# Four products that subtract the row maxima, each on a quarter of the contraction rows

### What does this kernel compute?

```python
def encoder(x, embed, ln1_g, ln1_b, ln2_g, ln2_b, W1, b1, W2, b2):
    h = embed[x]
    h = h + pos_encoding(h.shape[1], h.shape[2])
    scale = 1.0 / jnp.sqrt(jnp.asarray(D, dtype=h.dtype))
    for l in range(L):                      # L = 6, D = 256, DF = 1024
        scores = jnp.einsum('btd,bsd->bts', h, h) * scale
        probs = jax.nn.softmax(scores, axis=-1)
        mha = jnp.einsum('bts,bsd->btd', probs, h)
        h1 = layernorm(h + mha, ln1_g[l], ln1_b[l])
        ff = jnp.maximum(h1 @ W1[l] + b1[l], 0.0) @ W2[l] + b2[l]
        h = layernorm(h1 + ff, ln2_g[l], ln2_b[l])
    return h
```

### Which lines change?

`nm` now gets the 8 columns of maxima four times, at columns 0, 32, 64 and 96, from one broadcast source, so that after the transpose each quarter of 32 rows holds the same 8 rows. The mask `own` is built from a sum over the four quarters of the identity, and so holds the mask once per quarter. Each of the four `less_max` products then contracts over another quarter of the rows: 32 instead of 128.

```diff
         nm = sb("nm", [P, P], F32R)
+        nm_parts, own_rows = nm[:, :].rearrange("p (r a) -> p r a", r=TT), sb("own_rows", [P, P // TT])
         own = sb("own", [P, TT, P])
...
-                dve.tensor_copy(nm[:, 0:TT], negmax[:, :]).then_inc(nm_hi_ready, 1)
+                again = negmax[:, :].unsqueeze(1).broadcast_to([P, TT, TT])
+                dve.tensor_copy(nm_parts[:, :, 0:TT], again).then_inc(nm_hi_ready, 1)
                 dve.wait_ge(nm_hi_ready, u + 2)
-                dve.tensor_tensor(nm[:, TT:2 * TT], negmax[:, :], nm[:, 0:TT].bitcast(F32),
+                dve.tensor_tensor(nm_parts[:, :, TT:2 * TT], again, nm_parts[:, :, 0:TT].bitcast(F32),
                                   ALU.subtract).then_inc(nm_ready, 1)
...
-                    dve.wait_ge(own_ready, 1)
+                    dve.wait_ge(own_ready, 2)
...
-                dve.tensor_tensor(own[:, :, :], ident[:, 0:TT].unsqueeze(2).broadcast_to([P, TT, P]),
-                                  ident[:, TT:2 * TT].unsqueeze(2).broadcast_to([P, TT, P]),
+                dve.tensor_reduce(own_rows[:, :], ident[:, :].rearrange("p (r a) -> p a r", r=TT), AX_X,
+                                  ALU.add).then_inc(own_ready, 1)
+                dve.wait_ge(own_ready, 1)
+                dve.tensor_tensor(own[:, :, :], own_rows[:, 0:TT].unsqueeze(2).broadcast_to([P, TT, P]),
+                                  own_rows[:, TT:2 * TT].unsqueeze(2).broadcast_to([P, TT, P]),
                                   ALU.add).then_inc(own_ready, 1)
...
-                pe.matmul(ps_s[c][:, :], ones[:, :], nm_row[:, :, :].rearrange("p i t -> p (i t)"), start=False,
+
+                part = slice(P // TT * c, P // TT * (c + 1))
+                pe.matmul(ps_s[c][:, :], ones[part, :], nm_row[part, :, :].rearrange("p i t -> p (i t)"), start=False,
                           stop=True, skip_group_check=True).then_inc(less_ps, 1)
```

### What did one profiled run look like?

The page is one execution under the profiler, slowest core; times in us unless marked ns, Lnnn a source line. Parts: engine busy times, 40 slices in busy tenths (PEclk is TensorE's granted clock), DMA queues, the critical chain, the costliest instruction groups (busy, mean ns, idle before and its releaser), DMA issues. The chain is left out here.

```text
span 2886.5 us, 60625 instructions
## 1 busy us (share of the span) xinstructions
PE 2716.6 (94%) x20768; PEld 2444.7 (85%) x20768; DVE 2249.9 (78%) x5404; ACT 1422.1 (49%) x3042; POOL 1502.9 (52%) x1272
## 2 busy tenths in 40 slices
PE   4999999999999999999999999669999998999989
PEld 3899989998999899989998998558888887888878
DVE  5777887788777877787778777568887887888876
ACT  2555555555555455545554554446364463635432
POOL 6555565556555555565556556425353352534432
PEclk8999999999999999999999999769999999999999
DMA  5100010001000100010000020332222222221222
GB/s 121 50 15 15 19 51 15 15 19 51 15 15 19 44 17 20 12 51 15 15 19 21 15 77 15 116 111 68 75 63 66 70 61 64 69 76 57 68 69 84
DMA packets 57107, 134.12 MB, mean 46 GB/s; under 512 B 7329, under 2 KB 22817, under 8 KB 56865
## 3 DMA queue, kind: packets, MB, share of 16 engines
q1 hardware_dynamic: 55328, 126.84, 13.6%
q0 software_dynamic: 1536, 4.20, 0.8%
HBM read 90.38 MB, written 14.94 MB: 36 GB/s over the span
## 5 line engine op out<-in xcount | busy, mean ns | idle before, releaser
L298 POOL TENSOR_TENSOR hid_lo<-hid,hid_hi 128x512 fp32r<-128x512 f32 x384 | 504.0, 1320 | 64.8 <-ACT hid_hi L390 61.0
L385 ACT ACTIVATE hid<-ps_hid,b 128x512 f32<-128x512 f32 x384 | 264.5, 689 | 446.8 <-PE ps_hid L36 410.3
L1133 POOL TENSOR_TENSOR e_act_lo<-e_act_f,e_act_hi 128x512 fp32r<-128x512 f32 x144 | 187.7, 1304 | 535.2 <-ACT e_act_hi L1184 531.9
L34 PE MATMUL ps_hid<-w_hi,hid_lo 128*128 128x256 f32 x1536 | 444.1, 289 | 3.6 <-POOL hid_lo L298 3.6
L36 PE MATMUL ps_hid<-w_hi,hid_hi 128*128 128x256 f32 x1536 | 436.4, 284 | 0.0
L35 PE MATMUL ps_hid<-w_lo,hid_hi 128*128 128x256 f32 x1536 | 436.3, 284 | 0.0
L320 POOL TENSOR_TENSOR rs<-ve,minus_half 128x1 f32<-128x1 f32 x192 | 131.6, 686 | 523.8 <-DVE ve L587 523.8
L34 PE MATMUL ps_hid<-h1T_hi,w_lo 128*128 128x512 f32 x768 | 309.8, 403 | 11.6 <-issue 8.7
L35 PE MATMUL ps_hid<-h1T_lo,w_hi 128*128 128x512 f32 x768 | 305.6, 398 | 0.0
L34 PEld LDWEIGHTS ps_hid<-w_hi,hid_lo 128*128 128x128 f32 x1536 | 296.9, 193 | 5.9 <-POOL hid_lo L298 4.1
L36 PE MATMUL ps_hid<-h1T_hi,w_hi 128*128 128x512 f32 x768 | 301.4, 392 | 0.0
(11 more groups left out here) (221 smaller groups left out, 7983.4 us busy)
## 6 DMA issues: line engine op xcount, KB each, us to landing
e_w_lo<-lower SPq DMA_DIRECT2D x144, 384.0 KB, 3.0
hraw<-state SPq DMA_DIRECT2D x48, 512.0 KB, 2.9
w_raw<-in_w SPq DMA_DIRECT2D x12, 1024.0 KB, 10.3
w_raw<-in_moe SPq DMA_DIRECT2D x18, 384.0 KB, 3.8
lower<-e_w_lo SPq DMA_DIRECT2D x18, 384.0 KB, 2.6
out<-e_acc SPq DMA_DIRECT2D x8, 512.0 KB, 4.2
hidden<-state SPq DMA_DIRECT2D x7, 512.0 KB, 3.5
x_tok<-hidden SPq DMA_DIRECT2D x7, 512.0 KB, 4.8
```

Source lines behind the costliest of these rows:

```text
L34: pe.matmul(out, a[1], b[0], start=first, stop=False)
L298: pool.tensor_tensor(hid_lo[:, f, :], hid[f % 2][:, :], hid_hi[:, f, :].bitcast(F32), ALU.subtract).then_inc(hid_lo_ready, 1)
L385: act.activation(hid[f % 2][:, :], ps_hid[f % 2][:, :], ACT.Relu, bias=b1[:, f:f + 1]).then_inc(hid_ready, 1)
L1133: pool.tensor_tensor(lo[:, :], act_f[:, :], hi[:, :].bitcast(F32), ALU.subtract).then_inc(act_lo, 1)
```

### How fast was the old version?

| | before |
|---|---|
| median of 3 runs | 2877.2 us (2877.08 to 2879.05) |
| the profiled execution: its time / its span | 2888.68 us / 2886.5 us |
| PE busy (matmuls) | 2716.6 us (94%) |
| DVE / ACT / POOL busy | 2249.9 (78%) / 1422.1 (49%) / 1502.9 us (52%) |
| PE busy from 64 to 1740 us (encoder) | 1639.94 of 1676 us |
| PE busy from 892 to 927 us (a step) | 35.00 of 35 us |
| granted clock of PE, mean | 0.973 |

### What happened to the run time?

Run time stayed within half a per cent, down by 0.25%.

| | before | changed |
|---|---|---|
| median of 20 runs each | 2881.26 us (2877.08 to 2887.65) | 2873.73 us (2869.62 to 2879.03) |
| ratio | | 0.9975, 95% interval 0.9968 to 0.9982 |
| the profiled execution: its time / its span | 2888.68 / 2886.5 us | 2875.64 / 2873.8 us |
| PE busy | 2716.6 us | 2703.5 us |

What follows compares the result with a forecast made beforehand. PE was taken to bound the encoder; 42 steps at 0.40 us less each, 16.8 us in all, gave 2860.4 us, between 2849 and 2869 us. Chances: faster by over 0.2% 0.82, within 0.2% 0.12, slower 0.06.

Steps and rivals of the forecast that it cites:

- That PE is the limit, and the products lie on the path: Encoder, regular step: PE's matmuls follow without a gap, so the four subtracting products' 0.93 us count once per step, 48 times.
- That quarters work side by side, also when they add to PSUM: Four subtracting products on 32 rows each overlap; if not, only 0.2 us of switching is new per step, 2886.8 us.
- The size per step, put at 0.40 us: Four products in a regular step: 0.53 to 0.61 us instead of 0.93 us, so 0.32 to 0.40 us less.
- The 0.22 us that I had read as the way out of a split into quarters: Experts' scores: a pitch of 0.22 instead of 0.12 us behind quarter products, taken as 0.1 us for leaving the split.
- DVE's added work, put at nothing: Encoder, DVE: its wider writes of the maxima are hidden and cost no time.
- the 42 steps: Encoder: 42 of 48 steps gain 0.40 us each, 16.8 us; layers' last steps, where PE waits for DVE, give it back.
- The time I counted from: Whole kernel before the change: 2877.2 us, the starting time for the forecast of 2860.4 us.

### Why was the prediction wrong in size, and right about the overlap?

The cause of the gain, and of its being small: the four products on quarters of the rows shorten every step in which PE sets the pace by 0.30 us, and the change also put one DVE instruction more ahead of the encoder, with a small buffer for its result, which makes instructions of DVE start late at the layers' ends and in the first steps of a layer, and takes about half of the gain back. With the mask made in one instruction, without that buffer, so that no engine has one instruction more than before, the kernel took 2869.0 us, 13.6 us below the kernel before in the same group of measurements (2882.6); with the change as it was, 2873.7 us, 7.5 us below it (2881.3).

The steps are compared here by the encoder's 47 intervals, each from the first subtracting product of a step to that of the next: 30 regular ones, five into the last step of a layer, five out of it, five in the first step pair of a layer, where the loop over step pairs is entered anew, and two at the start.

- **That PE is the limit, and the products lie on the path: right.** The 30 regular intervals fell from 35.61 to 35.25 us, all alike.
- **That quarters work side by side, also when they add to PSUM: right.** The four products stand within 0.50 us instead of following each other every 0.23 us. With all four on the same quarter nothing overlaps: the kernel took 2898.2 us, 18 us more than before, and a regular step 35.93 instead of 35.25 us. The gain is the overlap, not the smaller number of rows.
- **The size per step, put at 0.40 us: too large.** The sum was a product of 0.23 us, three later starts of 34 to 60 ns each, and 0.2 us for the way in and out. It gave 0.32 to 0.40 us, and I took the upper end without a reason. The starts came only 3 or 4 ns apart, but going into the form and out of it cost 0.39 us and not 0.2 us: the product ahead and the first one behind have 0.2 us more to themselves together, and the next product starts 0.43 us after the first of the four. No weights are loaded ahead across the change of form, which fits this price. The whole passage went from 1.17 to 0.87 us: 0.30 us. The 0.22 us that I had read as the way out of a split into quarters follows another group, a split of the array's columns (128*32); that it came out alike (0.23 us) is luck. Further 0.06 us of a regular step came from the added instruction: put into the kernel before, it gives them too (35.55 us), and with as many instructions as before a regular step of the changed products takes 35.31 us, 0.30 us less.
- **DVE's added work, put at nothing, and with it the 42 steps: this is the step that failed.** I took only the layers' last steps to be without gain. I called the wider writes hidden, and the steps show no cost of them, but I left out the added instruction. In the trace of the changed kernel, apart from the ways out, only the 30 regular intervals gained; in the first step pair of a layer 35.61 became 35.8 us, and into a layer's last step 37.55 became 37.8 us, or 39.1 to 39.3 us where the granted clock fell to 0.50 after PE's longer wait. With as many instructions as before, 40 intervals gained 0.30 us, among them the first step pairs (35.31 us) and the ways into a layer's last step (37.25 to 37.28 us); only on the way out was the gain given back (40.53 to 40.57 us against 40.55). So 42 was nearly the right count without the added instruction. By the intervals of the changed kernel against those of the one with as many instructions as before, the added instruction cost 2.5 us in first step pairs and 5.6 us into last steps (2.8 us of them where the clock fell), and gave 2.0 us back in regular ones: 6.1 us net.
- **The time I counted from** was the median of three runs, 2877.2 us; that of 20 is 2881.3 us. That is 4.1 us of the 13.3 us between 2860.4 and 2873.7 us, and no step of the argument.
- **How the added instruction acts.** At one place per layer's end DVE's first norm starts 0.34 us late, without a wait on another engine. Its second norm then comes behind POOL's hid_lo instead of ahead of it and takes 1.56 instead of 0.48 us, and the maxima reach PE later (a wait of 1.97 instead of 1.74 us). In the first step pair of a layer another DVE instruction starts 0.27 us later than in the next pair; with the shorter steps of the change the second norm there comes behind hid_lo too, and takes 1.52 us, which with the instruction alone it does not. The Trainium skill, "SBUF — State Buffer", section on the two separate sides, says that DVE and GpSimd lock a shared pair of ports for a whole instruction, and the loser blocks; the trace agrees, 1.56 us beside POOL's work and 0.48 us without. The kernel before with that one instruction added, and no other change but its buffer, shows the same late start, and 38.11 us into a layer's last step against 37.55; with the maxima written four times as well it is the same 38.11 us, so the wider writes are not the cause there.
- **Why that place.** That the added instruction moves the code behind it, and not its buffer the data, is argued, not shown. "Runtime: NRT & Kernel Launch" of the Trainium skill, Instruction fetch mechanics, has it that an engine's code comes in blocks of 256 instructions; the page of the kernel before lists 135 instruction packets of 2.21 MB in all on one queue, 16 KB each, which fits. That the late instruction stands at the edge of such a block is argued too: in the changed kernel the last such packet ahead of the five late starts ended 0.10 to 0.57 us before them, while the delay is 0.33 to 0.34 us each time, so the packets do not show that DVE waits for one.
- **The rest of the sum.** By the intervals of the traces before and after: 10.9 us less in the regular ones, 1.0 us more in first step pairs, 4.1 us more on the way into last steps, 5.1 us less on the way out, and 0.8 us more at the start: 10.1 us less up to the last subtracting product. Most of the 5.1 us is not the change: three of the five ways out in the profiled execution before were long (41.8 to 43.3 us against 40.6 us) with the granted clock at 0.50 in them, and one after (41.9 us). The spans of the two executions differ by 12.7 us, so 2.5 us lie behind these intervals; the medians differ by 7.5 us.
- **Without the weight splitting at the layers' ends** the difference between the two kernels was 9.9 us, and the way into a layer's last step still gained nothing (35.61 before, 35.71 us changed). The splitting makes the wait there (37.55 us with it in the kernel before), but it alone is not what took the gain, as I thought at first: with as many instructions as before, the way in gained 0.30 us with the splitting in place.

What stays open: whether the added instruction acts through its code or through its buffer; why regular steps become 0.06 us shorter with it; and why the maxima written four times, with whole products, measured 5.2 us over before, where the one instruction more measured 0.8 us with the same regular steps in the trace. The kernel before itself differed by 2.6 us between the two measurements, and the mean granted clock with the fourfold writes was 0.972 against 0.975 before.

### What carries over to other kernels?

Products that use only a few rows and write to different banks can be run on quarters of the array at the same time, if each quarter has its own copy of the data; count 0.3 us for four of 512 columns here, not the 0.7 us of the three products that vanish, since going into the form and back costs 0.39 us, nearly two whole products of 0.23 us. For a gain of tenths of a microsecond per step, look at the step boundaries where another engine is the last to arrive, and at what else the edit adds: here one instruction ahead of a loop, with its buffer, cost 6 of the 13.6 us that the edit earned without it, and an edit that keeps the number of instructions on each engine is the fair comparison.

### What did the runs show that was not expected?

Four products of the 32-row form on the same quarter, between whole ones, are dearer than four whole ones: from the product ahead to the second one behind, 1.56 us against 1.17 us with 128 rows. Adding one DVE instruction, and its buffer, at the start changed the length of nearly every step of the encoder, by -0.06 us in the regular ones and by +0.55 us or more into a layer's last. And with two instructions held by POOL instead of one, PE's wait at a layer's end grew from 1.72 to 1.75 us before to 1.97 us, and only then did the granted clock fall right behind it: in two of five layers' ends in the changed kernel, in three of five in the kernel before with the instruction added, in none in the kernel before or in the changed one with as many instructions as before.
